# Gated linear attention in shape order: the half sums in four column groups of 256 columns, turned by two full transposes

**Profile.** The page is one execution under the profiler, slowest core; times in us unless marked ns, Lnnn a source line. Parts: engine busy times, 40 slices in busy tenths (PEclk is TensorE's granted clock), DMA queues, the critical chain, the costliest instruction groups (busy, mean ns, idle before and its releaser), DMA issues.

```text
span 2952.6 us, 58025 instructions
## 1 busy us (share of the span) xinstructions
PE 2769.1 (94%) x23081; PEld 1257.2 (43%) x23085; DVE 2487.0 (84%) x3270; ACT 2074.9 (70%) x3906; POOL 921.8 (31%) x1052
## 2 busy tenths in 40 slices
PE   8999999999999989999999999999887799878889
PEld 3222222235666622222222356666333265467755
DVE  8999999976777699999999767776889956899744
ACT  6999999976666579999999766665766434745232
POOL 1000000013444410000000134443477655299810
PEclk9999999999999999999999999999999999989999
DMA  2000000000000010000000000000000000000000
GB/s 95 7 16 17 17 17 16 16 8 1 2 2 1 2 55 11 17 16 17 16 17 12 13 1 2 1 2 28 1 1 0 10 1 1 0 1 1 1 1 15
DMA packets 29148, 33.62 MB, mean 11 GB/s; under 512 B 13195, under 2 KB 23438, under 8 KB 28622
## 3 DMA queue, kind: packets, MB, share of 16 engines
q1 hardware_dynamic: 28878, 29.92, 3.5%
HBM read 17.58 MB, written 7.34 MB: 8 GB/s over the span
## 4 chain that ended last, share of the span: by engine, by line
PE 67%; DVE 19%; ACT 8%; issue 4%; POOL 2%; DMA 0%; SPq 0%; DVEq 0%; POOLq 0%; PEldq 0%; ACTq 0%
PE banks L401 15%; PE banks L383 10%; DVE max_parts L528 7%; PE banks L376 5%; PE banks L1115 3%; PE banks L2143 2%; PE banks L1090 2%; PE banks L2128 2%; PE banks L2130 2%; PE banks L1027 2%; ACT probs L644 2%; PE banks L1133 2%; DVE banks L2994 2%; DVE state_keys L2991 2%; DVE banks L2996 2%
## 5 line engine op out<-in xcount | busy, mean ns | idle before, releaser
L528 DVE TENSOR_REDUCE max_parts<-banks 128x2 f32<-128x1024 f32 x1024 | 1169.7, 1215 | 7.3 <-PE banks L376 5.6
L644 ACT ACTIVATE probs<-banks 128x512 f32<-128x512 f32 x2048 | 1085.4, 600 | 56.3 <-PE banks L383 29.9
L383 PE MATMUL banks<-q_parts,k_parts 51*128 51x512 bf16 x2048 | 653.2, 384 | 5.2 <-ACT v_heads L603 1.5
L401 PE MATMUL banks<-probs,v_heads 128*9 128x256 f32 x8192 | 636.4, 382 | 8.2 <-ACT pv_copy L655 2.0
L376 PE MATMUL banks<-k_parts,q_parts 48*128 48x512 bf16 x2048 | 593.2, 384 | 10.0 <-DVE max_parts L528 6.4
L711 POOL CAST neg_max_parts<-neg_max 128x8 bf16<-128x8 f32 x64 | 12.9, 201 | 1118.0 <-DVE neg_max L533 1118.0
L383 PEld LDWEIGHTS banks<-q_parts,k_parts 51*128 51x128 bf16 x2048 | 151.8, 94 | 473.0 <-ACT probs L644 395.5
L401 PEld LDWEIGHTS banks<-probs,v_heads 128*9 128x9 f32 x8192 | 123.7, 88 | 380.7 <-issue 341.7
L1677 POOL TENSOR_TENSOR state_times_c<-state,c_row 128x1024 f32<-128x1024 f32 x63 | 147.9, 2352 | 94.5 <-ACT c_row L1993 56.5
L1871 DVE TENSOR_TENSOR_SCAN state<-banks,state_carry,state 128x512 f32<-128x512 f32 x128 | 157.3, 1270 | 6.4 <-ACT banks L1988 4.3
L2314 ACT ACTIVATE silu_a<-banks 128x512 f32<-128x512 f32 x80 | 47.7, 597 | 163.1 <-PE banks L2128 162.9
(11 more groups left out here) (527 smaller groups left out, 5054.2 us busy)
## 6 DMA issues: line engine op xcount, KB each, us to landing
outT_half<-pv_copy SPq DMA_DIRECT2D x248, 16.0 KB
prob_sums<-pv_copy SPq DMA_DIRECT2D x248, 2.0 KB
q_scratch<-qk_parts SPq DMA_DIRECT2D x8, 384.0 KB, 3.6
k_scratch<-qk_parts SPq DMA_DIRECT2D x8, 384.0 KB, 2.9
k_parts<-k_scratch SPq DMA_DIRECT2D x28, 96.0 KB
q_parts<-q_scratch SPq DMA_DIRECT2D x28, 96.0 KB
q_parts<-neg_max_rows SPq DMA_DIRECT2D x128, 3.0 KB
ffn_weights<-moe SPq DMA_DIRECT2D x1, 1928.0 KB, 7.8
```

The costliest lines, as they stand in the source:

```text
L383: nc.tensor.matmul(bank("exp", n, x)[:, :], K[p % 2][half_of(x, ROWS + PARTS), tile(t)], Q[p % 2][half_of(x, ROWS + PARTS), blk(j)], start ...
L401: i = nc.tensor.matmul(PVb[group:group + VD, cols], V[:, t + k, 2 * (s // NB) + x, :], PT[:, (n + k) % RING, x, cols], start=(t == 0 and c ...
L528: nc.vector.tensor_reduce(mxp[s % 2][:, :, u // NB, u % NB], Mb[m % 2].rearrange("p (x k) -> p x k", x=2), AX.X, ALU.max).then_inc(*maxed. ...
L644: nc.scalar.activation(PT[:, n % RING, x, :], bank("exp", n, x)[:, :], ACT.Exp, scale=float(HD) ** -0.5).then_inc(*exped.inc())
```

**Starting point.**

- time, median of 3 (lowest to highest): 2951.05 us (2946.16 to 2951.12)
- profiled execution: 2954.09 us, its span 2952.6 us, granted clock 0.978
- busy, share of the span: TensorE 94%, VectorE 84%, ScalarE 70%, GpSimd 31%
- chain that ended last: TensorE 67%, VectorE 19%, ScalarE 8%
- half sums, each of 2 lines: 64 float32 passes, median 604 ns
- transposes of the half rows: 128 passes, median 223 ns
- exponential of the half rows: 32, median 590 ns

**Reference program.**

```python
def chunk_gla(q, k, v, gk, C=64):
    g = jnp.cumsum(gc, axis=1)          # per chunk of 64 tokens
    g_last = g[:, -1]                   # the sum of the log decays of a chunk
    qg = qc * jnp.exp(g)
    kg = kc * jnp.exp(-g)
    A = jnp.einsum('cthd,cshd->chts', qg, kg) * jnp.tril(jnp.ones((C, C), q.dtype))
    o_intra = jnp.einsum('chts,cshe->cthe', A, vc)
    k_out = kc * jnp.exp(g_last[:, None] - g)
    chunk_kv = jnp.einsum('cthd,cthe->chde', k_out, vc)
    decay = jnp.exp(g_last)
    def step(S, inp):
        kv, dec, qg_c = inp
        o_inter = jnp.einsum('thd,hde->the', qg_c, S)
        return (S * dec[..., None] + kv, o_inter)
...
o_dense = gla_b(q1, k1, v, gk1)
o_sparse = gla_be(q_e, k_e, v, gk_e).sum(axis=1)     # gk_e = gk2 * (token is the expert's)
```

**Change tried.** The half sums are made by four matmuls of 256 columns instead of two of 512: column blocks 0 and 2 of 128 (r = 0) go to partitions 0 to 63, blocks 1 and 3 (r = 1) to partitions 64 to 127, dense and expert rows in their own group of 32 each. The exponential then covers 128 partitions by 256 columns, and two transposes of 128x128 leave in the bank the same layout as the four of 64x128 did. Nothing else is touched.

```diff
--- before.py
+++ after.py
@@ -818,7 +818,7 @@
         mask, prob = sb("expert_mask", [128, NT, NEXP]), sb("expert_prob", [128, NT, NEXP])
         rw, rws, et = sb("expert_weight", [128, NT]), sb("expert_weight_scaled", [128, NT]), sb("expert_tmp", [128, NT])
         half, half_dense = sb("half_mask", [128, NT, NEXP, 8]), sb("half_dense", [128, 4, 8])
-        eh_rows = sb("exp_half_rows", [64, KD])
+        eh_rows = sb("exp_half_rows", [128, KD // 2])
         falling = sb("falling", [128, 1, NEXP])
         tri_s = sb("same_expert_tri", [128, NT, 128], BF16)
         cum_s = sb("same_expert_cum", [128, NT, 128])
@@ -839,6 +839,7 @@
         o_t, o_q = sb("outT_tile", [128, 4, 128]), sb("out_square", [128, 4, 128])
         hv = lambda ap: ap.rearrange("p (h e) -> p h e", h=FH)
         flat = lambda ap: ap[:, :, :].rearrange("p y t -> p (y t)")
+        every_other = lambda ap, r: ap.rearrange("p (c r y) -> p r c y", r=2, y=128)[:, r, :, :]
         bc = lambda ap: ap.unsqueeze(2).broadcast_to([128, FH, DK])
         half_of = lambda x: slice(64 * x, 64 * x + 64)
         up = lambda ap: ap.unsqueeze(2).broadcast_to([128, ap.shape[1], NEXP])
@@ -1029,16 +1030,19 @@
             def halves(t):
                 pe.wait_ge(*bank_read("rows", t))
                 pe.wait_ge(masks_begun, 3)
-                nc.tensor.matmul(bank("rows", t)[0:32, :], half_dense[:, :, :].rearrange("p s x -> p (s x)"), gk[t % 2][:, 0, :], start=True, stop=True)
-                nc.tensor.matmul(bank("rows", t)[32:64, :], half[:, t, :, :].rearrange("p s x -> p (s x)"), gk[t % 2][:, 1, :], start=True, stop=True).then_inc(*halves_made.inc())
+                for r in range(2):
+                    for k, lhs in ((0, half_dense[:, :, :]), (1, half[:, t, :, :])):
+                        i = nc.tensor.matmul(bank("rows", t)[64 * r + 32 * k:64 * r + 32 * k + 32, 0:KD // 2], lhs.rearrange("p s x -> p (s x)"),
+                                             every_other(gk[t % 2][:, k, :], r), start=True, stop=True)
+                i.then_inc(*halves_made.inc())
 
             def turn_halves(t):
                 pe.wait_ge(halves_exped, t + 1)
                 pe.wait_ge(second_kept, t)
                 pe.wait_ge(q_masked, t)
                 pe.wait_ge(gate_made, t + 1 if t else 0)
-                for r in range(4):
-                    i = nc.tensor.transpose(Dbank[:, 256 + 64 * r:320 + 64 * r], eh_rows[:, tile(r)], g.ident[0:64, 0:64])
+                for c in range(2):
+                    i = nc.tensor.transpose(Dbank[:, 256 + 128 * c:384 + 128 * c], eh_rows[:, tile(c)], g.ident[:, :])
                 i.then_inc(*halves_turned.inc())
 
             def keys(t):
@@ -1485,7 +1489,7 @@
             def exp_half(t):
                 act.wait_ge(halves_made, t + 1)
                 act.wait_ge(halves_turned, t)
-                nc.scalar.activation(eh_rows[:, :], bank("rows", t)[0:64, :], ACT.Exp, scale=1 / 16.0).then_inc(*halves_exped.inc())
+                nc.scalar.activation(eh_rows[:, :], bank("rows", t)[:, 0:KD // 2], ACT.Exp, scale=1 / 16.0).then_inc(*halves_exped.inc())
 
             def copy_k1T(t):
                 act.wait_ge(k1_turned, t + 1)
```

**Estimate beforehand.** The prediction took TensorE to bound the kernel, with the half sums on its chain: 0.44 us x 30 tiles = 13.2 us, and the two first tiles could add 0.8 us; 2951.05 - 13.5 = 2937.5 us, range 2931 to 2944.

**Outcome.** About level: a run takes 0.41% less time than it did.

The kernel after takes 2941.23 us (median of 7 runs, 2936.29 to 2944.57) against 2950.48 us for the kernel before (7 runs, 2946.16 to 2956.55). The ratio is 0.9959 with a 95% interval of 0.9947 to 0.997, that is 12 us less (9 to 16 us). The profiled execution has a span of 2938.9 us at a granted clock of 0.977, 13.7 us less than the 2952.6 us of before.

What follows compares the result with a forecast made beforehand.

Steps and rivals of the forecast that it cites:

- What bounds the tile: Gated-linear-attention tile: TensorE bounds it, waits run without a gap from masked scores to sum of squares, half sums on that chain.
- The mechanism: Half sums: eight 256-column passes in four column groups, like the attention stage's 0.55 us; from 0.99 us, 0.44 us less a tile.
- The strided right side: Half sums: four streams do not overlap, eight passes take 1.7 us instead of 0.99, kernel 2972 us; slower had chance 0.04.
- Transposes and exponential: Turning the half rows: transposes some 0.1 us shorter, exponential about 0.2 us; neither counted, as ScalarE leads that stretch.
- first tile: The two first tiles, outside the 30 counted: could add 0.8 us together to the gain.
- The sum: 0.44 us x 30 tiles inside the two loops = 13.2 us, taken as 13.5 us for the kernel.
- The predicted time: Whole kernel: 2951.05 - 13.5 = 2937.5 us, range 2931 to 2944; faster had chance 0.87.

**Why the prediction was right, and where a term was off.**

**What bounds the tile: right.** The prediction said that TensorE's queue leads from the scores to the sum of squares and that the half sums lie on that chain. With the half sums made twice, the steady tile grew from 20.63 to 21.07 us and the kernel was back at the time of before (ratio 0.9995, 0.9986 to 1.0005). Work added at this place costs its full length. This holds for every tile of the loops but one in each block, told below.

**The mechanism: right, and it is the main cause of the gain.** The half sums went from two column groups of 32 to four. The eight passes of 256 columns then run four at a time, and the stretch falls from 0.99 to 0.57 us. With the same eight passes of 256 columns in two groups the stretch took 0.99 us, the tile 21.05 us, and the kernel the time of before (ratio 0.9995, 0.9986 to 1.0003). So it is the number of groups at work, not the width of a matmul. The prediction took the new length from the attention stage of the same kernel, where the product of probabilities and values takes 0.55 us; here it took 0.57. It called the two exactly the same shape, which they are not: the passes there have weights 9 columns wide, the half sums 32. This is the timeline of the kernel before:

```profile
400.39 0.62 PE L401 MATMUL banks<-probs,v_heads 128*9 128x256 f32 x8
```

The number of passes, their 256 columns and the four groups of partitions are the same, and that was enough.

The Trainium skill, TensorEngine Tiling (Array Packing), section Performance Considerations, says that a left-hand side 32 wide allows column tiling by four; by that rule the trace agrees, with four passes that start within 20 ns.

**The strided right side: no cost.** The prediction gave as its strongest counter-case that two separate 128-column pieces in each right side might keep the four streams apart, for 2972 us. That did not come true. With the half sums made twice, the third and fourth sets of four passes start 0.22 and 0.21 us after the set before; so do pairs of passes with contiguous right sides in two groups.

**Transposes and exponential not counted: right in the loop, wrong ahead of it.** The prediction left them out because ScalarE leads there, from the root mean square to the copy of the turned keys. After the change TensorE waits 0.46 us for that copy, where it waited 0.15 us, and issuing the two full transposes twice brought the wait to 0.24 us with the tile at 20.64 us and a ratio to before of 0.9956 (0.9942 to 0.997). The prediction's size of the saving was low: 0.1 us forecast, about 0.3 us more of waiting seen. Of these, 0.22 us come from two transposes instead of four. The other 0.09 us come with the full height: four full transposes left a wait of 0.24 us and four half-height ones one of 0.15 us, though each full one passes 128 columns instead of 64. The half-height ones began 0.53 us after the query transposes, the full ones 0.44 us; why was not tested. The exponential has a median of 443 ns after 590 (0.15 us shorter, not 0.2); nothing waited for it in the steady tiles.

In the first tile of each block it is otherwise. Its half sums run beside ScalarE's work, off the chain, and TensorE waits for the exponential. The chain of the first block, before and then after:

```profile
682.96 0.49 ACT exp_half_rows L1488
...
683.49 0.46 PE banks L1041 x4
683.95 0.60 PE banks L1059 x4
```

```profile
683.68 0.28 ACT exp_half_rows L1492
...
684.01 0.44 PE banks L1045 x2
684.45 0.45 PE banks L1063 x4
```

The exponential gives 0.21 us and the transposes with the key transposes behind them 0.17 us, about 0.38 us in each of the two blocks. The prediction allowed up to 0.4 us for each first tile and came close by luck: it gave no reason but the half sums, and the gain was of the two terms that it had put at nothing.

**The sum: slightly too large.** The prediction counted 0.44 us in 30 tiles, and 13.5 us in all with 0.3 us for rounding and first tiles. Measured on the trace, from the first output projection of a block to its last, the gain is 5.44 us in one block and 5.45 us in the other (321.42 less 315.98 us, and 321.42 less 315.97). These stretches hold 28 half sums of the two blocks. The second tile's half sums, ahead of the first projection, gave about 0.40 us in each block. So the 30 tiles gave 11.7 us where 13.2 us was forecast. With the 0.38 us of each first tile that makes 12.4 us; the ratio says 12 us. Two terms were mis-sized. The half sums gave 0.42 us, not 0.44 us. And one tile in each block gave 0.08 us instead of 0.42 us: the tile after the late routing went from 21.50 to 21.42 us only. The prediction took all tiles for alike, with nothing to hold the gain back.

In that tile the chain of the changed kernel leaves TensorE. This is that chain in the first block, cut to what matters (start us, us, what):

```profile
738.38 0.20 DVE expert_tmp L1253
...
740.67 0.25 DVE half_mask L1273
740.92 1.17 DVE scores_dense L1346 x2
742.09 2.19 DVE q_experts L1353
744.28 1.20 DVE scores_expert L1346 x2
745.48 0.61 DVE k_stats L1297
...
752.70 0.66 DVE state_end L1359 x2
...
753.81 0.42 DVE state_end L1364
754.23 0.14 issue
754.37 1.11 PE banks L1150 x2
```

VectorE chooses the experts of the last three blocks of tokens from 738.4 to 740.9 us, begins to mask the scores late, and from then on nearly all its work is on the chain until TensorE's sum of squares, which waits for it. The half sums lie beside it and saving on them is worth almost nothing. Before the change the chain of the same tile ran through TensorE, its half sums and the work ahead of the sum of squares included:

```profile
742.74 0.55 PE banks L1032
...
754.23 0.86 PE banks L1054 x2
755.09 1.03 PE banks L1146 x2
```

VectorE was about 0.1 us behind: with the half sums made twice the chain was TensorE's again and the tile 21.53 us, 0.11 us more. A gain ends where the second engine's line begins.

**The predicted time.** 2937.5 us was forecast from a median of 2951.05 us; 2941.23 us came. The medians lie 9.3 us apart and the ratio says 12 us with an interval of 9 to 16, so a median of seven runs is uncertain by as much as the difference of 3.7 us. The profiled executions differ by 13.7 us, which is not all the change's. Between the end of the second block and the end of the kernel, where the program is the same, the two traces differ by 4.8 us (892.5 and 887.7 us from the last addition to x). The granted clock differs there: it was 0.92 over the first 201.1 us behind the last output projection before the change, and 0.95 over the same work, 196.3 us, after it. The other way, the attention stages differ by 1.3 to 1.5 us, and at the start of the second block the granted clock was 1.00 before (1700 to 1738 us) and 0.96 after (1697 to 1735 us), where the same four passes of the cumulated sums took 3.19 us after 1.77. The stretch from the last addition to x to the end took 888.0, 891.0 and 887.3 us in the three experiments, so it follows no part of the change.

**What stays open.** The exponential was not taken alone. It was 128x256 when the half sums were doubled and 64x512 in the kernel with two groups, and the steady tile was 21.07 and 21.05 us, so it shows no effect of its own above 0.02 us a steady tile. The split of the first tiles' gain between exponential and transposes is read from the chain alone.

**What to carry to other kernels.**

Where small results of 32 rows stand on TensorE's path, count the column groups at work, not the matmuls: the same passes took 0.99 us in two groups and 0.57 us in four. Look for the nearest shape elsewhere in the trace and take its length. A part that nothing waits for in the loop can still be waited for in the first tile: look there too. Then ask tile by tile which engine comes second and by how much, since a tile that another engine leads within 0.1 us gives 0.08 us instead of 0.42.

**What the runs showed of the hardware.**

Eight float32 passes of 256 columns in four column groups cost 0.43 us when eight like them go ahead, and 0.57 us when they stand alone between matmuls of another tile shape: 0.14 us is spent at the ends. In front of the half sums the weight loads idle 0.76 us, although the reader of the bank had ended at 870.58 us, 0.53 us before they came, and behind them 0.41 us. Ahead of a load between two passes of the same full shape they idle 0.24 us (870.16 us). The Trainium skill, TensorEngine Tiling (Array Packing), section Tiling Modes, says that a change of the tiling mode drains TensorE; the trace agrees, with gaps of 0.76 and 0.41 us where the shape changes.

The weight loads of the second four passes, all over the full 128 rows, are recorded while the first four passes run:

```profile
871.13 0.40 PE L1035 MATMUL banks<-log_decay,half_mask 128*32 128x256 f32 x1
871.13 0.11 PEld L1035 LDWEIGHTS banks<-log_decay,half_dense 128*32 128x32 f32 x1
871.14 0.11 PEld L1035 LDWEIGHTS banks<-log_decay,half_mask 128*32 128x32 f32 x1
```

So by the records the next weights of a column group were loaded at 871.13 us, under passes that began at 871.11 us, and the second passes followed 0.24 us after the first.
